# One GpSimd rounding and a two-half source order in graph 1's first aggregation of a two-layer graph network

## The diff under test

Only graph 1 is touched. Its attention tile 0 is rounded by GpSimd (in step 0, ahead of its low part) and no longer by ScalarE, which rounds tile 1 alone, after GpSimd has rounded tile 0. Its first aggregation runs over sources 0 and 1 for all four output tiles, then over sources 2 and 3 for all four, where it ran over all four sources tile by tile; the number of matmuls is the same. The four accumulators stay open together, and each is complete only in the second half. The wait on the second layer's exp, ahead of output tile 3, is met in the first half.

```diff
-                    aggregate(TY2[t], a_hi, a_lo, y2_hi, y2_lo, t,
-                              arrive=alpha_tile if t == 0 else None).then_inc(ty2_done, 1)
+                    if at.is_step(0):
+                        aggregate(TY2[t], a_hi, a_lo, y2_hi, y2_lo, t, (0, 1), alpha_tile if t == 0 else None)
+                    else:
+                        aggregate(TY2[t], a_hi, a_lo, y2_hi, y2_lo, t,
+                                  arrive=alpha_tile if t == 0 else None).then_inc(ty2_done, 1)
+                if at.is_step(0):
+                    for t in range(T):
+                        aggregate(TY2[t], a_hi, a_lo, y2_hi, y2_lo, t, (2, 3),
+                                  alpha_tile if t == 0 else None).then_inc(ty2_done, 1)
...
                     if at.is_step(-1):
-                        for t in range(ACT_ROUNDED):
-                            round_alpha(t)
+                        wait(act, alpha_hi_ready, at.tile(2, 0))
+                        round_alpha(1)
...
             def alpha_split(at, t):
-                if t >= ACT_ROUNDED:
+                if t >= ACT_ROUNDED or at.is_step(0) and t == 0:
```

## The program it belongs to

```python
Xw = X @ Wv + bv
e = leaky_relu((Xw @ aw[:d])[:, None, :] + (Xw @ aw[d:])[:, :, None] + ab, 0.2)
alpha = A * exp(e)
transition = alpha / (sum(alpha, -1) + 1e-12)
for k in range(3):                     # two aggregations
    H = H + Xk @ Wk[k] + bk[k]
    Xk = transition @ Xk
x = layernorm(x + relu(H))
weight = adj * exp((x Wq + bq) @ (x Wk + bk)^T)
x = layernorm(x + weight / sum(weight, 2) @ (x Wv + bv))
```

## Baseline

| what | value |
|---|---|
| time, median of 3 | 632.85 us (632.72 to 633.01) |
| the profiled execution: its time, its span | 632.61 us, 630.5 us |
| TensorE busy, share of the span | 616.3 us, 98% |
| VectorE busy | 538.3 us, 85% |
| ScalarE busy | 333.4 us, 53% |
| GpSimd busy | 330.1 us, 52% |
| granted TensorE clock from 44 to 52, 52 to 60, 60 to 68 us | 1.00, 0.82, 0.97 |

### One profiled run, no edit

How to read it: one execution, slowest core, us unless ns; L and a number is a source line. 1 busy time by engine, 2 the same in 40 slices (tenths; PEclk the granted TensorE clock), 3 DMA queues, 4 the chain that set the end, 5 groups by cost and what they waited for, 6 DMA issues and landing times.

```text
span 630.5 us, 12158 instructions
## 1 busy us (share of the span) xinstructions
PE 616.3 (98%) x4200; PEld 570.4 (90%) x4200; DVE 538.3 (85%) x1389; ACT 333.4 (53%) x681; POOL 330.1 (52%) x423
## 2 busy tenths in 40 slices
PE   8998999999999999999999999999999999999995
PEld 6897999999999999989999999999999999899984
DVE  6689798997978889898897979889798997978986
ACT  4555264655646465464655646455464655546434
POOL 1638345483654637445483654647455473624642
PEclk9998999999999999999999999999999999999998
DMA  8512111313023131212323023131211312020001
GB/s 290 211 35 77 42 34 68 118 68 116 3 74 111 68 118 41 93 52 69 118 68 118 1 78 108 67 119 55 93 40 68 118 68 84 2 86 33 29 7 67
DMA packets 14796, 49.05 MB, mean 78 GB/s; under 512 B 2059, under 2 KB 4110, under 8 KB 12686
## 3 DMA queue, kind: packets, MB, share of 16 engines
q1 hardware_dynamic: 11744, 43.79, 19.9%
q10 hardware_dynamic: 2990, 4.49, 2.6%
HBM read 39.85 MB, written 8.42 MB: 77 GB/s over the span
## 4 chain that ended last, share of the span: by engine, by line
PE 85%; DVE 4%; ACT 4%; DMA 2%; issue 2%; POOL 2%; ACTq 0%; POOLq 0%; DVEq 0%
PE bank L360 38%; PE bank L406 13%; PE bank L408 7%; PE bank L328 6%; PE bank L349 4%; PE bank L345 4%; PE bank L344 4%; PE bank L478 2%; PE bank L482 2%; PE bank L479 2%; PE bank L466 2%; ACT alpha L694 1%; ACT alpha L700 1%; DMA si_row<-si_line 1%; PE bank L537 1%
## 5 line engine op out<-in xcount | busy, mean ns | idle before, releaser
L360 PE MATMUL bank<-y_hi,alpha_hi 128*128 128x256 f32 (+1 forms) x512 | 146.0, 285 | 3.3 <-POOL alpha_lo L1184 2.5
L360 PE MATMUL bank<-y_hi,alpha_lo 128*128 128x256 f32 (+1 forms) x512 | 145.5, 284 | 0.0
L360 PE MATMUL bank<-y_lo,alpha_hi 128*128 128x256 f32 x512 | 145.0, 283 | 0.0
L1184 POOL TENSOR_TENSOR alpha_lo<-alpha,alpha_hi 128x512 fp32r<-128x512 f32 x60 | 80.5, 1342 | 90.5 <-ACT alpha_hi L706 88.0
L360 PEld LDWEIGHTS bank<-y_hi,alpha_hi 128*128 128x128 f32 x512 | 98.2, 192 | 6.0 <-POOL alpha_lo L1184 2.9
L360 PEld LDWEIGHTS bank<-y_hi,alpha_lo 128*128 128x128 f32 x512 | 97.9, 191 | 0.6
L360 PEld LDWEIGHTS bank<-y_lo,alpha_hi 128*128 128x128 f32 x512 | 98.2, 192 | 0.0
L360 PE MATMUL bank<-v_hi,p_hi 128*128 128x258 f32 x256 | 73.8, 288 | 0.1
L360 PE MATMUL bank<-v_hi,p_lo 128*128 128x258 f32 x256 | 72.4, 283 | 0.0
L360 PE MATMUL bank<-v_lo,p_hi 128*128 128x256 f32 x256 | 72.0, 281 | 0.0
L929 DVE TENSOR_TENSOR alpha<-alpha,adj_sb 128x512 f32<-128x512 f32 x64 | 58.7, 918 | 3.7 <-ACT alpha L700 3.7
(11 more groups left out here) (148 smaller groups left out, 1859.6 us busy)
## 6 DMA issues: line engine op xcount, KB each, us to landing
adj_sb<-in_adj_t_dram SPq DMA_DIRECT2D x16, 1024.0 KB, 4.7
x_sb<-in_x_dram SPq DMA_DIRECT2D x16, 512.0 KB, 4.2
out_dram<-shared SPq DMA_DIRECT2D x15, 512.0 KB, 3.7
xt<-in_x_t_dram SPq DMA_DIRECT2D x14, 512.0 KB, 5.3
si_row<-si_line ACTq DMA_DIRECT2D x14, 256.0 KB, 3.5
xt<-in_x_t_dram SPq DMA_DIRECT2D x4, 256.0 KB, 5.3
shared<-in_w_all_dram ACTq DMA_DIRECT2D x2, 256.0 KB, 4.5
out_dram<-shared SPq DMA_DIRECT2D x2, 256.0 KB, 2.4
```

What stands on the lines that cost most here:

```text
L360: last = pe.matmul(dst[:, 0:y.shape[-1]], a[:, j, nodes(t)], y[:, j, :], start=(j == 0 and n == 0), stop=(j == T - 1 and n == 2))
L1184: pool.tensor_tensor(alpha_lo[:, at.slot(1), t, :], alpha[:, t, :], plain(alpha_hi[:, at.slot(1), t, :]), ALU.subtract).then_inc(alpha_lo_ ...
```

## Timing with the edit

The kernel needs nearly the same time, 0.49% less.

The changed kernel takes 629.62 us (629.00 to 630.57) against 632.82 us before, both the median of six runs: ratio 0.9951, 95% interval 0.9938 to 0.9963, so 2.3 to 3.9 us are saved. The profiled execution has a span of 627.8 us, 630.5 before.

The account below looks back on a forecast made before the run. TensorE was taken to bound the kernel. Of a 4.1 us hole, about 0.6 us becomes a new wait; the gain, 67.30 - 63.5 = 3.8 us less 0.2 for rounding, gives 629.2 us, range 627.9 to 631.2.

Parts of the forecast that it names:

- the term that it mis-sized: Ahead of the next projection's tile 2: about 0.6 us becomes a new wait on VectorE's fourth y1 tile.
- Main cause: Graph 1's first aggregation: TensorE's waits for GpSimd and the clock drop go, a hole of 0.40 + 2.07 + 1.64 = 4.1 us.
- 0.2 us for rounding: Taken off the 3.8 us gain at the projection's tile 2, as rounding of the sum.
- The step that failed: VectorE ahead of the projection: GpSimd finishing 1.8 us sooner brings the fourth y1 tile from 64.44 to perhaps 63.5.
- The way to the other side: VectorE's g_lo and p products slowed, y1 no earlier, TensorE stalls over 2 us in projection, clock drops: 633.5 us; slower 0.03.

## Review

### Why the prediction was right, and the term that it mis-sized

**Main cause, as predicted.** The time fell from 632.82 to 629.62 us because TensorE no longer waits for GpSimd in graph 1's first aggregation and no longer runs behind that wait at half clock. Before, it idled 0.40 and 2.07 us and then issued 18 matmuls in 3.78 us, 0.21 us apart, with the granted clock at 0.50 from 58 to 60 us; after, 48 matmuls run without a break, 0.12 us apart, and the granted clock is 1.00 from 52 to 60 us. The aggregation takes 5.74 us in place of 10.21, 4.47 us less. The forecast added the two waits and the slower matmuls up to 4.1 us. A bracketed idle time counts from the end of an overlapped matmul; from issue to issue the two waits cost 0.55 and 2.22 us, which brings the sum to 4.4.

In what follows, "on the clock before" takes 0.56 us off a time of the changed kernel, as its first aggregation began at 53.42 us in the profiled execution and that of the kernel before at 52.86. The end of the aggregation was forecast at 58.7 and came at 58.6 on that clock.

**The clock follows the wait.** With the two-half order alone TensorE waited 0.60 us for the last source and 0.72 us for y1, with tile 0's rounding moved to GpSimd alone 0.67 and 0.41 us, and in the changed kernel 1.32 us for y1. Behind each of them the granted clock stayed 1.00. Only the idle 0.40 and 2.07 us of the kernel before were followed by the lower level; whether the 2.07 us alone would have been, no run shows. The two paces, 0.21 and 0.12 us, go with a granted clock of 0.50 and of 1.00, which are the levels of 1.2 and 2.4 GHz. The Trainium skill, "TensorE: Matmul & The Clock Gate", Part 1, lists these two as the states of this clock, and the traces agree.

**Not all is kept, as predicted, but the term was too small.** Tile 2 of the next projection needs the fourth y1 tile from VectorE. The forecast let that tile come 0.9 us sooner (63.5 for 64.44), since GpSimd would be done 1.8 us sooner, and put the new wait at 0.6 us. GpSimd's last low part did end 2.06 us sooner, but y1 only 0.20 us sooner (64.24 on the clock before), and the wait was 1.32 us, or 1.49 from issue to issue. So 2.89 us of the stretch from the first aggregation to the second were kept where 3.8 were forecast. The forecast then took off 0.2 us for rounding, a term that no row gives a reason for. That the median came within 0.4 us of the forecast 629.2 is in part luck: the six executions of the changed kernel spread over 1.6 us, and the medians differ by 3.20 us where the stretch gives 2.89. With y1 computed ahead of the last two low parts of p (the second layer's attention weights) the wait is gone and the kernel takes 628.3 us, 1.3 us less: what the wait kept back is real time.

**Why y1 came no sooner.** The step that failed took VectorE to be relieved by half of what GpSimd was done earlier. But GpSimd is not done after its last low part: its four additions of a bias row follow at once, and did so before the change too, as its timeline there shows:

```profile
56.72 4.15 POOL L1225 TENSOR_TENSOR x_bv<-x,bv_row 128x256 f32<-128x256 f32 x4
```

VectorE works through four p products (p times the adjacency) and their low parts ahead of y1's last tiles. Start to start, in us, the last column with the bias additions held back until y1 was there:

| VectorE operation | before | after | bias additions after y1 |
|---|---|---|---|
| p products 0 and 1 | 1.62 | 2.23 | 2.23 |
| low part of p 0 | 1.69 | 1.70 | 1.71 |
| p product 2 | 1.02 | 1.15 | 0.60 |
| low part of p 1 | 1.67 | 1.14 | 0.60 |
| p product 3 | 1.14 | 1.15 | 0.60 |
| low part of p 2 | 1.14 | 1.15 | 0.61 |
| low part of p 3 | 1.05 | 0.60 | 0.59 |

GpSimd's earlier work only moved the overlap. Before, the first p product took 0.60 us, just ahead of a GpSimd rounding; now a low part, from 51.25 us, runs beside it and it takes 1.22. The bias additions lie beside the four operations from p product 2 to the low part of p 2. Of the 0.98 us that two low parts of p gained, 0.77 was lost on the others; the sum is 9.12 for 9.33. With the bias additions held back until y1 was there, the five last operations took 0.6 us each, the wait vanished and the kernel took 627.6 us. That GpSimd's work beside VectorE sets y1 is thus shown.

The rows show how the size comes about. In the changed kernel each of the first seven of these VectorE operations had a GpSimd operation beside it and ended 0.54 to 0.56 us after that one did: at 54.11 after the rounding that ended at 53.57, at 55.80 after the low part that ended at 55.26, at 60.40 after the last addition, which ended at 59.84. Alone such an operation takes 0.68 us. So its length went by how long the GpSimd operation beside it still had to run, as if it were held until that was nearly over; no run tested this by itself.

The Trainium skill, "SBUF — State Buffer", section "Who interferes with whom", says that a VectorE instruction with two SBUF inputs contends with a GpSimd instruction that reads SBUF, and one with at most one SBUF input, outside the two-port modes, does not. The traces agree: the p products and low parts, with two, took 1.22 us beside the bias additions and 0.68 us alone, while y1, which takes its first input from a PSUM bank, took 0.48 us both ways: in the kernel before, its first tile, from 59.89 us, ran beside the additions, and the fourth, from 63.96, with GpSimd idle. GpSimd paid as well: its four bias additions took 4.62 us beside VectorE's operations and 3.07 us after y1.

**Two parts, one gain.** Rounding tile 0 on GpSimd alone gave 629.4 us, the two halves alone 629.9 us, both together 629.6 us. Each removes enough of the hole to bring TensorE to the wait for y1 (0.41, 0.72 and 1.32 us), and beyond it neither can add anything.

**The way to the other side did not come.** It was that GpSimd's earlier work slows VectorE's `g_lo` and p products so far that y1 comes no earlier, that TensorE stalls over 2 us in the projection, and that the clock falls there. The first of these nearly held, by the p products and not by `g_lo` (1.41 us for two, before and after), but the stall was 1.32 us and the granted clock stayed at 1.00.

### What to carry to other kernels

When a wait of the bounding engine is removed, look up which engine it meets next and at what time: here the next wait took back about 1.5 of the 4.47 us that were freed, so either half of the change alone was worth nearly as much as the whole (2.65 and 2.89 us of the stretch, for 2.89). An engine that finishes earlier relieves its neighbour only if it then stands still; if it goes straight to its next operations, the contention is moved and not removed, so list which operation lies beside which after the shift. Work that nobody needs yet, here the bias additions and the last low parts of p, is best ordered behind the operation that the bounding engine waits for.

### What was not expected of the hardware

TensorE's waits of 0.41 to 1.32 us in the changed kernels left the granted clock at 1.00, where the kernel before, with 0.40 and 2.07 us idle, paid 1.6 us on top in slower matmuls. And one VectorE operation of 128x512 that takes 0.60 us from start to start took 1.01 us beside a 128x512 rounding on GpSimd, 1.15 us beside its 128x256 additions and up to 1.70 us beside a 128x512 low part: which GpSimd operation lies beside it matters, not only that one does.
